# Two-layer cross-attention kernel: where TensorE takes the odd side step of a gap

## The edit

In batches 0 to 2 the side step of the odd slot is issued in front of the values of the gap instead of behind them. In batches 3 to 7 the order is as it was.

```diff
                 beside(j, 2 * pair)
+                if j < WIDE_FROM:
+                    beside(j, 2 * pair + 1)
                 for i in range(values_at(j, pair)):
                     values(taken)
                     taken += 1
-                beside(j, 2 * pair + 1)
+                if j >= WIDE_FROM:
+                    beside(j, 2 * pair + 1)
```

## The program it belongs to

```python
x = x + L0_xattn(layernorm(x), ctx)            # rotary q, k; temporal bias; sigmoid gate
x = x + tanh(((layernorm(x) @ w) @ a1) @ a2 + bias)
x = x + L1_xattn(layernorm(x), ctx, ctx, mask) # mask is all ones
x = x + experts(layernorm(x))                  # 8 experts, top 2
# in both attentions:
scores = einsum('bhqd,bhkd->bhqk', q, k) * scale   # (+ bias in the first)
out = einsum('bhqk,bhkd->bhqd', softmax(scores), v)
```

## The kernel as it stood

| | |
|---|---|
| median of 3 runs | 566.13 us (564.79 to 567.99) |
| profiled execution, its own time | 565.75 us |
| its span | 564.2 us |
| PE busy | 508.7 us (90%) |
| ACT busy | 434.1 us (77%) |
| DVE busy | 278.4 us (49%) |
| POOL busy | 168.3 us (30%) |

### One profiled run, no edit

One profiled execution on the slowest core, in us unless ns is written; L12 is line 12 of the kernel. 1 busy time (PEld: TensorE's weight loads), 2 busy tenths in 40 slices (PEclk: granted clock), 3 DMA queues, 4 the chain that ended last, 5 costly groups with the idle time before them and its releaser, 6 DMA issues.

```text
span 564.2 us, 15361 instructions
## 1 busy us (share of the span) xinstructions
PE 508.7 (90%) x6338; PEld 260.1 (46%) x6338; DVE 278.4 (49%) x739; ACT 434.1 (77%) x496; POOL 168.3 (30%) x202
## 2 busy tenths in 40 slices
PE   7779898989889898899999999999999999998995
PEld 4434545445345544454555444444443443443344
DVE  5866556864785446553523252326343623450254
ACT  1265577777668787887988999899989988999832
POOL 4476817485685306840001001100000000000000
PEclk9788999999999999999999999999999999999996
DMA  8586965398568513671464383149112920000000
GB/s 270 157 264 207 292 214 151 130 291 264 131 189 271 168 43 95 220 231 52 96 146 146 95 167 93 60 106 230 57 37 69 222 75 7 7 1 2 6 6 16
DMA packets 51584, 74.53 MB, mean 132 GB/s; under 512 B 11146, under 2 KB 40050, under 8 KB 51506
## 3 DMA queue, kind: packets, MB, share of 16 engines
q1 hardware_dynamic: 40258, 37.54, 26.4%
q0 software_dynamic: 5632, 24.07, 12.7%
q10 hardware_dynamic: 5616, 11.86, 6.6%
HBM read 39.95 MB, written 18.83 MB: 104 GB/s over the span
## 4 chain that ended last, share of the span: by engine, by line
PE 59%; ACT 14%; issue 10%; DVE 8%; POOL 5%; DMA 3%; ACTq 1%; DVEq 0%
PE ps L539 26%; PE ps L515 16%; ACT probs L1167 9%; PE ps L450 3%; PE ps L440 2%; PE ps L669 2%; ACT ctx_turned L1167 1%; DVE k_swapped L1476 1%; PE ps L444 1%; ACT ctx_tokens L1167 1%; DMA k_scratch<-k_parts 1%; ACT k_parts L1192 1%; PE ps L551 1%; ACT ctx_normed L1167 1%; DMA wvg_columns<-in_wvg_columns 1%
## 5 line engine op out<-in xcount | busy, mean ns | idle before, releaser
L1167 ACT ACTIVATE probs<-ps 124x1024 f32<-124x1024 f32 (+1 forms) x305 | 296.3, 1025 | 53.1 <-PE ps L520 41.7
L515 PE MATMUL ps<-q_side,k_side 64*124 64x256 bf16 (+1 forms) x1664 | 162.0, 290 | 35.3 <-ACT probs L1167 26.6
L539 PE MATMUL ps<-probs,values 124*9 124x256 f32 (+1 forms) x2440 | 162.8, 382 | 0.0
L515 PEld LDWEIGHTS ps<-q_side,k_side 64*124 64x124 bf16 (+1 forms) x1664 | 79.6, 131 | 142.0 <-ACT probs L1167 74.7
L539 PEld LDWEIGHTS ps<-probs,values 124*9 124x9 f32 (+1 forms) x2440 | 52.8, 90 | 64.6 <-issue 17.4
L1051 POOL TENSOR_TENSOR post_rstd<-post_rstd,power 128x2 f32<-128x2 f32 x12 | 8.5, 712 | 194.0 <-DVE post_rstd L1691 126.5
L520 PE MATMUL ps<-bias_near,bias_w 64*124 64x84 bf16 (+1 forms) x416 | 42.2, 200 | 0.0
L1167 ACT ACTIVATE ctx_tokens<-ps 124x1024 f32<-124x1024 f32 (+1 forms) x37 | 38.0, 1026 | 5.0 <-PE ps L515 4.0
L1476 DVE SCALAR_TENSOR_TENSOR k_swapped<-ps,beta_products,k_table_sb 32x496 f32<-32x496 f32 (+2 forms) x64 | 40.4, 632 | 0.9
L1167 ACT ACTIVATE ctx_turned<-ps 124x1024 f32<-124x1024 f32 (+1 forms) x37 | 37.9, 1025 | 3.4 <-PE ps L515 2.4
L1167 ACT ACTIVATE ctx_normed<-ps 124x1024 f32<-124x1024 f32 (+1 forms) x37 | 37.9, 1026 | 2.4 <-PE ps L515 1.6
(11 more groups left out here) (256 smaller groups left out, 633.3 us busy)
## 6 DMA issues: line engine op xcount, KB each, us to landing
k_side<-k_scratch SPq DMA_DIRECT2D x24, 400.2 KB, 8.1
k_scratch<-k_parts POOLq DMA_DIRECT2D x16, 372.0 KB, 4.9
k_side<-k_parts SPq DMA_DIRECT2D x45, 124.0 KB, 2.4
q_side<-q_parts SPq DMA_DIRECT2D x63, 64.0 KB, 2.4
v_scratch<-values POOLq DMA_DIRECT2D x4, 936.0 KB, 8.8
values<-v_scratch SPq DMA_DIRECT2D x4, 936.0 KB, 13.9
v_scratch<-v POOLq DMA_DIRECT2D x12, 288.0 KB, 5.0
mask_q<-in_mask POOLq DMA_DIRECT2D x8, 400.5 KB, 4.5
```

What stands on the lines that cost most here:

```text
L515: last = pe.matmul(ps[0:width, bank, SQ * i:SQ * (i + 1)], kst[rows, j % 2, 2 * g + i, at], qst[rows, query_slot(j, run), 2 * g + i, :], s ...
L539: last = pe.matmul(ps[32 * i:32 * i + VC, ACC + g // 2, SQ * (g % 2):SQ * (g % 2) + SQ], v[0:rows, j % 2, t, h, :], probs_of(u)[0:rows, SQ ...
L1167: act.activation(probs_of(u)[0:rows, :], ps[0:rows, s:s + 2, :].rearrange("p a n -> p (a n)"), ACT.Exp)\
```

## A guess before measuring

TensorE was taken to set the pace where the change acts, with single waits for ScalarE remaining. 566.1 + 2.8 (adjacent steps) + 0.7 (post-processing) - 2.0 (earlier keys) = 567.6 us; predicted 567.5 us, range 564.5 to 570.5 us.

## On the chip

The edit cost 0.74% of the run time.

The changed kernel takes 569.34 us (median of 20 runs, 566.41 to 573.8) against 565.4 us for the kernel before (20 runs, 563.68 to 567.99): ratio 1.0074, 95% interval 1.0053 to 1.0096, so slower by about 4 us. The spread is wider than before. The profiled execution took 572.3 us with a span of 569.3 us, so it lies in the upper part of that spread: its mean granted clock is 0.972, where the median of the 20 executions is 0.979. What its trace shows of a lower clock is more than the usual execution has.

The account below looks back on a forecast made before the run.

Parts of the forecast that it names:

- within 0.5%: Whole kernel: time within 0.5% of the kernel before, chance 0.56, against 0.12 for faster and 0.32 for slower.
- Nothing new for gaps with a lone odd step: Gaps with only an odd step: the 1.05 us values move behind it, wait for nothing new, and the gap keeps its length.
- Steps right behind what they depend on: Query product behind its spread, sample behind the centring, third weight fold behind the second: 0.8 to 1.05 us each, about 2.8 us.
- Post-processing: Post-processing step three slots behind its tokens: up to 1 us more in each of two batches, taken as 0.7 us in all.
- ScalarE's earlier keys: ScalarE's key copies from odd slots, fed 1.05 us sooner: four give at most 4.2 us, of which 2.0 us counted.
- The second key product: Batch 2, gap with value and key step: would wait for VectorE's two reads, but 1.10 us of first key product covers most.
- The prediction's way to the other side: Exposed waits replace next-gap waits for ScalarE, and earlier key copies give the whole 4.2 us: about 562.5 us; faster by over 0.5%: 0.12.

Follow-up runs that it names:

- the first four experiments: Changed kernel with slot 45 put back, 567.57 us; kernel before with slot 45 alone moved, 569.21; changed kernel with zero products filling the wait, 569.32; with tanh earlier, 566.46.

## Afterwards

### Why the prediction was right on the direction, and which step it missed

The kernel became slower, 565.4 to 569.34 us, inside the forecast range of 564.5 to 570.5 us but 1.8 us above the forecast of 567.5 us. As a change it is +3.9 us where the sum had +1.5 us (566.1 us, the start of the sum, was 0.7 us above the later median of the kernel before). The outcome that got the best chance, within 0.5%, did not come; the loss was 0.74%.

**Main cause.** TensorE goes through a batch of 52 units (slots) in gaps of two: scores, side step of the even slot, values, side step of the odd slot. ScalarE makes each unit's exponential between its scores and its values. A side step taken ahead of the values loses the 1.05 us of work that covered the wait for its input. TensorE keeps the order of its program and is about 90% busy, so an exposed wait mostly moves everything behind it. The largest item is the second post-processing tokens in slot 45 of batches 1 and 2. Their wait for the residual grew from 0.7 to 1.7 us, and moving this step alone cost 3.3 us (569.21 against 565.94 us, interval 1.8 to 4.9 us). The wait was set on ScalarE: the tanh that makes the residual stands behind the exponential of unit 46, whose scores TensorE issues just ahead of slot 45. With the tanh one unit earlier and TensorE's order left as changed, the wait fell to 0.32 us and the kernel to 566.46 us, ratio 1.0009 (0.9981 to 1.0038). Up to 0.8 us of this recovery may be the tanh's own gain, as the kernel before waited 0.72 us at each of the two places.

**Nothing new for gaps with a lone odd step.** The prediction held that such a gap keeps its length. This step failed at slot 45: the values moved behind the step, but the step's input did not come earlier, and the gap grew by the 1.0 us of waiting. It is right where the step's input is ready early.

**Steps right behind what they depend on, 2.8 us forecast.** Right in kind and nearly in size. The three steps (a query product, a sample, a weight fold), moved alone, cost 3.1 us (568.29 against 565.18 us, interval 1.8 to 4.4 us); their waits are 0.8, 1.4 and 0.6 us, where the sample waited 0.4 us before. That is 2.4 us of added waiting; the weight fold's 0.6 us lies under the 0.8 to 1.05 us that the prediction gave each.

**Post-processing, 0.7 us forecast.** This step of the sum failed, in place and size. The prediction looked at the distance from the first tokens to the spread three slots later; the spread has no wait in either trace. It did not follow the next link, from the spread through ScalarE's tanh to the second tokens, both in odd slots. As both moved by the same 1.05 us the distance between them seemed unchanged. But the tanh's place in ScalarE's order is tied to a pair of scores, and that pair did not move: what stood between it and the second tokens shrank by the values of one gap. It cost 3.3 us by itself: 2.0 us of waiting, and the rest is of the size of one drop of the clock (below).

**Left out: the value step of slot 25 in batch 1.** It needs a bank that VectorE frees only at the end of its rotation of the keys, and VectorE came to that late, behind other work. The wait grew from 0.8 to 1.8 us. At full clock this cost only 0.1 us, as the next key step then no longer waited 0.62 us for its bank: with slot 45 put back, the scores ahead of the wait and that key step lie 5.24 us apart instead of 5.16 us. Where half clock followed, as in the changed kernel's trace, the same stretch took 6.87 us, 1.7 us more. With slots 45 and 25 both put back the ratio is 1.0016 (0.9993 to 1.0039), with slot 45 alone 1.0041 (1.0012 to 1.0070); the intervals overlap, so what slot 25 costs in the median stays open.

**ScalarE's earlier keys, 2.0 us of gain forecast.** Right in kind, and the size came out, though from a wrong count: the prediction took four key steps in odd slots (at most 4.2 us), but the tables have three, slots 7, 11 and 25 of batch 2 (at most 3.15 us). In the trace of the changed kernel two of them shortened their stretch, by 1.0 us (5.04 instead of 6.05 us around the gap with a value step and a key step) and by 0.8 us (6.00 instead of 6.79 us around slot 25), where waits of 0.86 and 0.65 us for an exponential are gone. The second key product did not wait for its bank, as the prediction held. Over the whole span ScalarE waits 14.0 us for key products instead of 18.1 us. Two kernels that both have the three adjacent waits, one with the other odd steps ahead too (but for slots 25 and 45), took 566.12 and 568.29 us, a gain of 2.2 us.

**The balance.** Taken singly the parts are 3.3 + 3.1 + 0.1 - 2.2 = 4.3 us, and the whole is 3.9 us. Each measured part is uncertain by more than 1 us, so no interaction is needed to explain this, nor can one be ruled out. The prediction's way to the other side was that the new waits replace waits that come anyway; the traces show this at slot 25 alone. Its 562.5 us does not quite follow from its terms, as 566.1 - 4.2 is 561.9 us.

**TensorE's clock.** The prediction had no term for it. In the profiled execution of the changed kernel each of the three waits of 1.7 or 1.8 us was followed by about 3.5 us at a granted clock near 0.54, and 1.6 us of extra time. It isn't a sure consequence: with slot 45 alone moved, the same 1.70 us was followed by 0.57 once and by 1.00 once in one execution. Over all executions the median of the mean granted clock is 0.979, against 0.982 in 35 executions of the kernel before. From this, the estimate of the clock's share is 567.4 x 0.021 - 563.5 x 0.018 = 1.8 us of the 3.9 us (567.4 and 563.5 us are the median spans). Executions with the same clock say much the same: at a mean of 0.980 to 0.983 the changed kernel has a median of 567.65 us (6 executions) and the kernel before 566.23 us (17), so 1.4 us of difference are left. And the added waiting less the gain of the keys, 2.4 + 2.0 + 0.1 - 1.8 = 2.7 us, leaves 1.2 us of the 3.9 us. So the clock's share is likely 1 to 2.5 us, as an estimate. An intervention didn't confirm it: with zero products filling most of the wait at slot 45 the profiled execution kept full clock at both places, but the kernel took 569.32 us, 0.7 us less than the changed one by the ratios with an uncertainty of 1.9 us. How much of the loss is clock therefore stays open; that the waits themselves are a loss doesn't, as the three adjacent steps cost 3.1 us with the clock hardly changed (0.9836 and 0.9837 on average).

### What to carry to other kernels

Before moving a step ahead of work on a busy engine that keeps its program's order, ask for each of its instances when its input is ready, and follow the chain through every other engine's fixed order: what stands ahead of the producer there, and did that move too? A step whose input is long ready may move for free or gain by feeding its readers earlier; one whose input is made just in time loses the work that covered it, unless a wait further on shrinks by as much. So decide by instance: here five instances (slot 45 twice, and three steps right behind their producers) lost more than all the others gained, and moving the tanh by one place in ScalarE's order took back nearly the whole loss.

### What the runs showed of the hardware

In the traced executions there are eight waits of 1.70 to 1.79 us at slots 45 and 25. Five of them were followed by a granted clock of half for about 3.5 us, and three by full clock; one execution has both (0.57 and 1.00 behind the same wait of 1.70 us). In the changed kernel, where three of three were followed, TensorE had been busy for 86 to 98% of the 10 to 12 us ahead of each wait. In one execution two shorter waits close together, 1.33 and 0.83 us, were followed by half clock too; the kernel before has a wait of 1.32 us there without the second, and kept full clock. The time of the changed kernel goes with the clock: its fastest executions had a mean granted clock of 0.984 to 0.985 and its slowest 0.969. Its 20 executions spread over 7.4 us, those of the kernel before over 4.3 us, and over 6.2 us in the 35 beside the first four experiments.
